# Second expert layer of two experts as products of fp16 halves, with VectorE's order changed around it

**Profile.** How to read it: one execution, slowest core, us unless ns; L and a number is a source line. 1 busy time by engine, 2 the same in 40 slices (tenths; PEclk the granted TensorE clock), 3 DMA queues, 4 the chain that set the end, 5 groups by cost and what they waited for, 6 DMA issues and landing times.

```text
span 186.3 us, 3022 instructions
## 1 busy us (share of the span) xinstructions
PE 177.2 (95%) x1053; PEld 142.1 (76%) x1053; DVE 121.5 (65%) x315; ACT 120.4 (65%) x210; POOL 61.8 (33%) x70
## 2 busy tenths in 40 slices
PE   6799999989999999999999999799999999999992
PEld 6666455447695888899888998688898888889781
DVE  0761989999971996179664179965609441675694
ACT  2346979679994989997953992396695181341240
POOL 7296000658044034038018113521500320505050
PEclk9999999999999999999999999999999999999999
DMA  4899998246992158949979971799690640223635
GB/s 154 281 419 406 377 343 283 67 121 242 260 216 70 32 194 211 270 68 326 260 164 313 268 71 56 268 268 173 176 193 0 216 61 4 28 29 31 145 123 207
DMA packets 30542, 34.43 MB, mean 185 GB/s; under 512 B 9688, under 2 KB 26560, under 8 KB 30528
## 3 DMA queue, kind: packets, MB, share of 16 engines
q1 hardware_dynamic: 26592, 29.78, 54.7%
q0 software_dynamic: 3072, 4.14, 13.2%
q10 hardware_dynamic: 864, 0.33, 0.8%
HBM read 26.94 MB, written 5.26 MB: 173 GB/s over the span
## 4 chain that ended last, share of the span: by engine, by line
PE 63%; DVE 21%; DMA 7%; issue 4%; ACT 2%; SPq 1%; DVEq 0%
PE bank L1165 26%; PE bank L1151 20%; PE bank L1080 4%; DVE conv L865 3%; DMA decay_rows<-decay_t 3%; PE bank L1198 3%; DMA x_sb<-x 2%; PE bank L1189 2%; DMA slots_t<-slots 2%; PE bank L1211 2%; DVE hid L879 2%; PE bank L1199 1%; DVE w L973 1%; PE bank L1179 1%; DVE w1s L850 1%
## 5 line engine op out<-in xcount | busy, mean ns | idle before, releaser
L1165 PE MATMUL bank<-w,hid 128*128 128x256 f32 x256 | 56.8, 379 | 0.0
L1165 PEld LDWEIGHTS bank<-w,hid 128*128 128x128 f32 x256 | 48.1, 190 | 6.7 <-issue 0.5
L1151 PE MATMUL bank<-slots_t,w1s 128*128 128x256 f16 x384 | 44.2, 272 | 1.3 <-DVE eo L947 1.2
L576 ACT ACTIVATE hid<-bank,b,fc_back 128x256 f32<-128x256 f32 x64 | 34.0, 575 | 15.5 <-PE bank L1151 12.9
L1151 PEld LDWEIGHTS bank<-slots_t,w1s 128*128 128x128 f16 x384 | 37.4, 99 | 7.4 <-issue 2.1
L462 POOL DMA_INDIRECT moe_rows<-eo,row_i x16 | 26.0, 1622 | 51.3 <-DVE eo L947 48.7
L441 POOL DMA_INDIRECT slots<-xn_rows,gather_i x16 | 21.0, 1314 | 50.0 <-DMA slots_t<-slots 35.5
L1080 PE MATMUL bank<-xn_t,win 128*128 128x512 f32 x72 | 32.4, 597 | 0.6 <-DVE conv L865 0.6
L865 DVE SCALAR_TENSOR_TENSOR conv<-bank,taps,conv 128x510 f32<-128x510 f32 (+2 forms) x30 | 21.7, 742 | 5.7 <-ACT conv L536 4.9
L1080 PEld LDWEIGHTS bank<-xn_t,win 128*128 128x128 f32 x72 | 13.1, 190 | 14.7 <-issue 14.7
L850 DVE SCALAR_TENSOR_TENSOR w1s<-w,to_half,w1s 128x2048 f16<-128x2048 f32 x8 | 18.8, 2346 | 5.5 <-ACT w1s L511 5.5
(11 more groups left out here) (177 smaller groups left out, 203.9 us busy)
## 6 DMA issues: line engine op xcount, KB each, us to landing
w<-fc_w SPq DMA_DIRECT2D x16, 1024.0 KB, 8.0
decays<-decay_rows SPq DMA_DIRECT2D x4, 512.0 KB, 5.3
x_sb<-x SPq DMA_DIRECT2D x2, 512.0 KB, 5.8
moe_rows<-eo SPq DMA_DIRECT2D x2, 512.0 KB, 12.5
b<-fc_b SPq DMA_DIRECT2D x8, 128.0 KB, 9.2
xn_rows<-xh SPq DMA_DIRECT2D x2, 512.0 KB, 7.2
w<-x SPq DMA_DIRECT2D x1, 1024.0 KB, 5.4
w<-moe_rows SPq DMA_DIRECT2D x4, 256.0 KB, 3.8
```

The costliest lines, as they stand in the source:

```text
L576: A.activation(hid[:, e % 2, f, :], bank[FC1_BANKS[f % NB1]][:, 0:CAP], ACT.Gelu, bias=b1[:, e, f:f + 1], scale=fc1_back[:, e:e + 1]).then ...
L1151: last = T.matmul(dst, w1s[:, e % 2, a, k, f * P:(f + 1) * P], slots_t[:, e % 2, b, k, :], start=(k == 0 and (a, b) == PRODUCTS[0]), stop= ...
L1165: last = T.matmul(dst, hid[:, e % 2, f, rows], w2[:, e % 3, f, :], start=(f == 0), stop=(f == FT - 1))
```

**Timings so far.**

| | before |
|---|---|
| median of 3 runs | 187.93 us (187.55 to 189.18) |
| profiled execution | 187.75 us |
| its span | 186.3 us |
| TensorE matmul busy | 177.2 us, 95% |
| VectorE busy | 121.5 us, 65% |
| ScalarE busy | 120.4 us, 65% |
| GpSimd busy | 61.8 us, 33% |
| granted TensorE clock | full in all 40 slices |
| chain that ended last, by engine | PE 63%, DVE 21%, DMA 7% |
| chain, by line | fc2 (L1165) 26%, fc1 (L1151) 20% |

**Task.**

```python
xn = _layernorm(x, axis=-1)                       # 1024 tokens x 256
# state-space layer: 4 sequences of 256 tokens, 4 heads of 128 channels
z, xBC, dt = split(xn @ W_in.T)
xBC = silu(causal_conv4(xBC)); dt = softplus(dt + dt_bias)
Y = ssd(x * dt, -exp(A_log) * dt, B, C)           # decayed lower-triangular mixing per head
g = (Y + x * D) * silu(z)
s = (g * rsqrt(mean(g * g) + EPS) * norm_w) @ W_out.T
# mixture of experts: 8 experts, top 2, 256 slots each, hidden 1024
h = gelu(einsum('ecd,edh->ech', disp, fc1_w) + fc1_b)
eo = einsum('ech,ehd->ecd', h, fc2_w) + fc2_b
y = sum over both choices of gate * eo[expert, slot]
out = x + s * silu(y)
```

**Modification.** fc2 of experts 5 and 7 takes three fp16 products. For each of the two, ScalarE squares the fc2 weights and later writes their scaled high half; TensorE sums the squares over partitions in the matmul group that serves the fc1 weights; VectorE computes the scales, splits the hidden layer in pairs of tiles, and writes the low half of the weights. The inverse roots of the row means were computed one sequence at a time in steps 3, 4 and 6 and after the last step; now they are computed for two sequences at once, after the rows of expert 5 and after the last step. In step 5 the head sum goes behind `expert_rows`. Buffers of earlier stages are used again for the halves.

```diff
+    SPLIT = (5, 7)
...
+        hids = halves(x_sb[:, :, :].rearrange("p t c -> p (t c)"))
+        w2s = halves(win[:, :, :].rearrange("p k c -> p (k c)")[:, 0:PARTS * FT * DM // 2])
...
+            def square_w2(e):
+                act.wait_ge(w2_loaded[e % 3], 16 * (e // 3 + 1))
+                A.activation(junk2, w2[:, e % 3, :, :].rearrange("p f c -> p (f c)"), ACT.Square,
+                             accum_out=squares2[:, e:e + 1]).then_inc(w2_squared, 1)
+
+            def high_w2(e):
+                act.wait_ge(scales_ready, e + 1)
+                if e > SPLIT[0]:
+                    act.wait_ge(fc2_psum, CH * (e - 1))
+                A.activation(w2s[:, 0, :, :].rearrange("p f c -> p (f c)"),
+                             w2[:, e % 3, :, :].rearrange("p f c -> p (f c)"), ACT.Copy,
+                             scale=to_half2[:, e:e + 1]).then_inc(w2_high, 1)
...
                 if e + 2 < E:
                     high_w1(e + 2)
+                if e + 1 in SPLIT:
+                    high_w2(e + 1)
...
                     bias_rows(e + 1)
+                if e + 2 in SPLIT:
+                    square_w2(e + 2)
                 if e in (3, 5):
                     square_g(e // 2)
...
             def scales(e):
...
+                if e - 1 in SPLIT:
+                    second_scales(e - 1)
                 dve.sem_inc(scales_ready, 1)
+
+            def second_scales(e):
+                one = slice(e, e + 1)
+                link(V.tensor_scalar(exps2[:, one].bitcast(U32), sums2[:, one].bitcast(U32), 24, None,
+                                     ALU.logical_shift_right))
+                step(power(to_half2[:, one], exps2[:, one], -1.0, 77))
+                step(power(hid_scale[:, one], exps[:, one], -1.0, 77 - 5))
+                link(V.tensor_tensor(exp_both[:, one].bitcast(I32), exps[:, one].bitcast(I32),
+                                     exps2[:, one].bitcast(I32), ALU.add))
+                link(power(fc2_back[:, one], exp_both[:, one], 1.0, -149))
+                link(V.tensor_scalar(back_gate[:, :, e], slot_gate[:, :, e], fc2_back[:, one], None, ALU.mult))
+
+            def last_scales():
+                e = E - 1
+                dve.wait_ge(sums_psum, E)
+                V.tensor_scalar(sums2[:, e:E], bank[TRANSPOSED][:, 1:2], TINY, None, ALU.max).then_inc(sums_read, 1)
+                dve.wait_ge(sums_read, E)
+                second_scales(e)
+                dve.sem_inc(scales_ready, 1)
+
+            def split_hidden(e):
+                scale = hid_scale[:, e:e + 1]
+                for f in range(0, FT, 2):
+                    two = hid[:, e % 2, f:f + 2, :]
+                    high, low = hids[:, 0, f:f + 2, :], hids[:, 1, f:f + 2, :]
+                    dve.wait_ge(hid_ready, e * FT + f + 2)
+                    V.tensor_scalar(high, two, scale, None, ALU.mult).then_inc(hid_high, 1)
+                    dve.wait_ge(hid_high, (splits_to(e) - 1) * FT // 2 + f // 2 + 1)
+                    V.scalar_tensor_tensor(low, two, scale, high, ALU.mult, ALU.subtract).then_inc(hid_split, 1)
+
+            def low_w2(e):
+                dve.wait_ge(w2_high, splits_to(e))
+                V.scalar_tensor_tensor(w2s[:, 1, :, :].rearrange("p f c -> p (f c)"),
+                                       w2[:, e % 3, :, :].rearrange("p f c -> p (f c)"), to_half2[:, e:e + 1],
+                                       w2s[:, 0, :, :].rearrange("p f c -> p (f c)"),
+                                       ALU.mult, ALU.subtract).then_inc(w2_split, 1)
...
                 if e + 2 < E:
                     scales(e + 2)
+                elif e == E - 2:
+                    last_scales()
+                if e + 1 in SPLIT:
+                    split_hidden(e + 1)
                 if e in (3, 5):
                     gated(b)
-                if e in (3, 4, 6):
-                    row_scales((e - 2) // 2)
...
-                if e in (2, 3, 5):
+                if e in (2, 3):
                     sum_heads((e - 1) // 2)
+                if e == E - 2:
+                    low_w2(e + 1)
                 expert_rows(e)
+                if e == 4:
+                    low_w2(e + 1)
+                if e == 5:
+                    sum_heads(2)
+                    row_scales(0, 4)
                 if e in (0, 3, 6):
                     scan_mix((e + 1) // 2)
             gated(SEQS - 1)
             sum_heads(SEQS - 1)
-            row_scales(SEQS - 1)
+            row_scales(4, 8)
...
             def weight_squares(e):
-                pe.wait_ge(w1_squared, e + 1)
                 pe.wait_ge(sums_read, e - 1)
+                if e - 1 in SPLIT:
+                    pe.wait_ge(w2_squared, splits_to(e - 1))
+                    last = T.matmul(bank[TRANSPOSED][:, 1:2], ones[:, :], squares2[:, e - 1:e], start=True, stop=True)
+                if e < E:
+                    pe.wait_ge(w1_squared, e + 1)
...
             def fc2(e, h):
...
-                pe.wait_ge(hid_ready, (e + 1) * FT)
+                if e in SPLIT:
+                    pe.wait_ge(w2_split, splits_to(e))
+                else:
+                    pe.wait_ge(hid_ready, (e + 1) * FT)
...
                 for f in range(FT):
-                    last = T.matmul(dst, hid[:, e % 2, f, rows], w2[:, e % 3, f, :], start=(f == 0), stop=(f == FT - 1))
+                    if e in SPLIT:
+                        if f % 2 == 0:
+                            pe.wait_ge(hid_split, (splits_to(e) - 1) * FT // 2 + f // 2 + 1)
+                        for a, b in PRODUCTS:
+                            last = T.matmul(dst, hids[:, a, f, rows], w2s[:, b, f, :],
...
             def row_sums(b):
                 pe.wait_ge(gsum_ready, b + 1)
                 pe.wait_ge(mix_ready, 2 * max(b, 1) + 2)
+                if b == 2:
+                    pe.wait_ge(sums_taken, 1)
...
-                    if e + 2 < E and e != 1:
+                    if e != 1:
                         weight_squares(e + 2)
```

More of the change, by code:

```diff
@@ L133, in layer @@
         squares = sb("squares", [P, EXPERTS])
+        squares2 = sb("squares2", [P, EXPERTS])
+        sums2 = sb("sums2", [P, EXPERTS])
+        exps2 = sb("exps2", [P, EXPERTS])
+        to_half2 = sb("to_half2", [P, EXPERTS])
+        hid_scale = sb("hid_scale", [P, EXPERTS])
+        exp_both = sb("exp_both", [P, EXPERTS])
+        fc2_back = sb("fc2_back", [P, EXPERTS])
+        back_gate = sb("back_gate", [P, CH, EXPERTS])
         sums = sb("sums", [P, EXPERTS])
@@ L146, in layer, with halves @@
             "p (c h l) -> p c h l", c=2, h=HT)
-        s_out = win[:, :, :].rearrange("p k c -> p (k c)")[:, 0:2 * DM].rearrange("p (t c) -> p t c", c=DM)
+        was_conv = conv[:, :, :].rearrange("p j l -> p (j l)")
+        def halves(a):
+            return a.bitcast(F16).rearrange("p (a f c) -> p a f c", a=PARTS, f=FT)
+        hids = halves(x_sb[:, :, :].rearrange("p t c -> p (t c)"))
+        w2s = halves(win[:, :, :].rearrange("p k c -> p (k c)")[:, 0:PARTS * FT * DM // 2])
+        s_out = was_conv[:, 4 * SPAN:5 * SPAN].rearrange("p (t c) -> p t c", c=DM)
+        junk2 = was_conv[:, 5 * SPAN:7 * SPAN].bitcast(F16)
         was_xh = xh[:, :, :, :].rearrange("p t a c -> p (t a c)").bitcast(F32)
@@ L218, in layer @@
         scales_ready = sem("scales_ready")
+        w2_squared = sem("w2_squared")
+        w2_high = sem("w2_high")
+        w2_split = sem("w2_split")
+        hid_high = sem("hid_high")
+        hid_split = sem("hid_split")
         w1_high = sem("w1_high")
@@ L305, in proj_index, with splits_to @@
             return PROJ.index((kind, j)) + 1
+        def splits_to(e):
+            return SPLIT.index(e) + 1
         block = ctx.enter_context(nc.Block())
@@ L838, in scales @@
                 dve.wait_ge(sums_psum, e)
+                if e - 1 in SPLIT:
+                    step(V.tensor_scalar(sums2[:, e - 1:e], bank[TRANSPOSED][:, 1:2], TINY, None, ALU.max))
                 V.tensor_scalar(sums[:, one], bank[TRANSPOSED][:, 0:1], b1_total[:, one], TINY, ALU.add, ALU.max
@@ L841, in scales @@
                 dve.wait_ge(sums_read, e)
+                dve.wait_ge(dve_steps, chained[0])
                 link(V.tensor_scalar(exps[:, one].bitcast(U32), sums[:, one].bitcast(U32), 24, None,
@@ L946, in expert_rows, with row_scales @@
                     dve.wait_ge(fc2_psum, e * CH + h + 1)
-                    V.scalar_tensor_tensor(eo[:, u, h, :], bank[FC1_BANKS[h]][:, 0:DM], slot_gate[:, h, e:e + 1],
+                    gate_now = (back_gate if e in SPLIT else slot_gate)[:, h, e:e + 1]
+                    V.scalar_tensor_tensor(eo[:, u, h, :], bank[FC1_BANKS[h]][:, 0:DM], gate_now,
                                            eo[:, u, h, :], ALU.mult, ALU.add).then_inc(eo_ready, 1)
[L950 to L955, removed]
+            def row_scales(first, end):
+                dve.wait_ge(rows_summed, end)
+                ms, y_, t_ = (rms[:, k, first:end] for k in range(3))
```

(24 more changed lines are left out.)

**Outcome.** The kernel now needs 1.4% less time.

| | before | after |
|---|---|---|
| median in the first comparison | 187.87 us (187.55 to 189.18) | 185.62 us (184.37 to 186.12) |
| ratio, 95% interval | | 0.9859 [0.9815, 0.9903] |
| median in a third comparison, both kernels unchanged | 187.85 us | 184.59 us |
| ratio, 95% interval | | 0.9807 [0.9759, 0.9856] |
| profiled execution, its span | 187.75, 186.3 us | 186.12, 184.6 us |

The kernel became faster by 1.4%, and by 1.9% in the third comparison. In some executions, also of the kernel before, the mean granted TensorE clock is 0.991 of full speed or less and the time 1 to 3 us longer, and the first profile of the changed kernel (186.12 us, 0.991) is such an execution.

A forecast was written before the change was run, and what follows sets the result against it. TensorE was taken to set the time in the expert steps, provided VectorE and ScalarE keep pace. Terms -3.2 (fc2), -0.9 (wait) and +0.3 (row sums) gave about 3.8 us less: 184.1 us, range 182.9 to 186.2.

The forecast's parts named there:

- fc2 cheaper by about 1.6 us per expert: On TensorE, fp32 fc2 of about 7.0 us becomes three fp16 products of about 5.4 us; two experts save about 3.2 us.
- the forecast's own rows: Profile rows before the change: 32 fp32 matmuls of 56.8/256 = 0.222 us, against 48 fp16 ones of 44.2/384 = 0.115 us.
- The wait in step 3, 0.9 of 1.15 us regained: TensorE's wait before expert 5's first products, for expert 3's rows, shrinks by 0.9 us as inverse roots leave step 3.
- the added squares on ScalarE: In step 3, squares of fc2 weights 5, 1.9 us, precede the squares of g that the head sum needs.
- 0.3 us back before the row sums: Sequence 2's row sums wait for sums and roots behind expert 5's rows, costing about 0.3 us.
- 4 to 5 us for the halves of the activations and 2.3 us for the low half of the weights: Estimated added VectorE work: activation halves 4 to 5 us, low half of the weights about 2.3 us per expert.
- The feared way to 189 us: VectorE's halves run long; expert 7's fc2, last mix and scatter wait over 4 us in steps 6, 7; slower: 0.04.
- "The tail is unchanged and starts earlier": The kernel's end after the expert steps was to keep its length and start earlier; no term of its own.
- whether VectorE's last mixing matrices are ready for TensorE: The last sequence's mixing matrices should still be ready just as fc2 of expert 7 ends.
- the 4.89 us that the forecast had for them: VectorE's idle time before expert 6's rows, 4.89 us, which the second split was to about fill.

**Why the prediction was right, and where it was not.**

The forecast was 184.1 us, from a sum of 3.8 us less. The kernel took 185.62 us in the first comparison and 184.59 us when both kernels were run again, so direction and range held, and the first number was 1.5 us over the likeliest case. Below, a mix is one call of `mixed` on TensorE, and the tail is the time from the start of the last mix to VectorE's last operation.

**The main cause.** In the steps of the experts TensorE is the limit, and the change takes work off it while VectorE's new order keeps it from waiting. From the first to the last mix TensorE needed 87.80 us before and 84.10 us after, in both profiles of the changed kernel: 3.70 us, of which the cheaper fc2 of two experts is 3.34 us. Each part alone brings little. With the new order alone the kernel took 187.10 us against 187.88 us, with the fp16 halves alone 187.68 us, and with both 185.62 and 184.59 us. The halves alone keep the old wait of 1.15 us for VectorE's rows on TensorE, add two of 0.60 and 0.72 us, and make the tail 1.0 us longer, which eats most of what the products save.

**fc2 cheaper by about 1.6 us per expert: right.** From its start to the next work an fc2 of 6.91 us (161.67 to 168.58) became one of 5.24 us, 1.67 us less (by the forecast's own rows 7.1 and 5.5 us, where it wrote 7.0 and 5.4; the difference stands). The Trainium skill, page "FP8 and Floating Point Precision", section "TensorE Precision Notes", says that true fp32 takes four passes through the array; three products would then cost three quarters, by estimate 5.2 us, and the trace agrees with 5.24.

**The wait in step 3, 0.9 of 1.15 us regained: a little low.** All of it went; from the start of fc2 of expert 3 to the next fc1 the time fell from 8.23 to 6.93 us, by 1.30 us. As forecast, the added squares on ScalarE held the squares of g, and VectorE waited 0.98 us for them, but the rows still left at 117.47 us and TensorE came for their bank at 118.09.

**0.3 us back before the row sums: the wait right, another cost left out.** The wait is 0.27 us, but the sums of the squares on TensorE were put at nothing: from the start of fc1 of expert 7 to its third tile the time rose from 1.77 to 2.39 us, because the sums of the squares of the fc2 weights stand there as well; in fc1 of expert 5 the same stretch rose from 1.90 to 2.20 us. Together 0.92 us. By luck these terms cancel: -3.34 - 1.30 + 0.92 = -3.72 us, against the -3.8 us of the forecast.

**4 to 5 us for the halves of the activations and 2.3 us for the low half of the weights: right.** The first, which named no row, came out at 4.7 us, four pairs of 0.49 and 0.75 us, from 124.08 to 128.82 us for expert 5; the low half took 2.35 us. The feared way to 189 us, with TensorE waiting over 4 us for the halves, did not come: from the first mix to the last, TensorE's only wait is the 0.27 us.

**"The tail is unchanged and starts earlier": the step that failed.** The tail took 15.67 and 15.61 us in the two profiles of the changed kernel, 15.30 before. The forecast asked whether VectorE's last mixing matrices are ready for TensorE, and they were (done at 165.68 us, last mix at 166.58). It did not follow what stands behind them on VectorE, the first half of expert 7's rows. From the second half of expert 6's rows, which waits for TensorE's fc2, through those matrices to the first half of expert 7's rows VectorE takes 5.93 us in both kernels (160.00 to 165.93, and 159.67 to 165.60), while the fc2 of expert 7 on TensorE beside it became 1.67 us shorter. So these rows now come 0.98 us ahead of the last mix and not 2.65. GpSimd, which waits for them, starts its last scatter 2.20 us after the last mix and not 1.45, and the reload of the summed rows starts 6.0 us after it and not 5.2. The reload is slower, too: its slowest quarter took 4.9 and 4.8 us from issue to landing, 4.1 before. The silu of its third quarter starts 11.7 and 11.6 us after the last mix, 10.2 before, and VectorE's multiplications wait 1.15 and 0.94 us for it. Only 0.37 and 0.31 us of that reach the end: VectorE's addition behind them took 1.59 us before, beside additions on GpSimd (from 179.13 us for 2.50 us), and takes 0.69 us now that it starts when GpSimd is done.

The splits are not what did this. They did more than fill the 4.89 us that the forecast had for them: the first half of expert 6's fc2 was ready near 156 us, and VectorE took up its rows at 158.53. But the last scatter of expert 6 landed 3.73 us after its start, at 165.4 us, before the first rows of expert 7 were done (166.1 us). That landing is next in line: with expert 7's first rows taken ahead of the matrices, its scatter did wait for it, and the reload started 5.5 us after the last mix; but its slowest quarter took 5.5 us, the silu of the third quarter still started 11.7 us after the last mix, and the tail stayed at 15.69 us. With expert 6's first rows taken early as well, the reload started no sooner (5.4 us), its slowest quarter took 4.8 us, that silu started after 10.5 us, and the tail was 15.40 us; that kernel took 184.52 us beside 184.59 us. With expert 7 back in fp32 the tail was 15.33 us.

What makes the reload slower stays open. In all five profiles with expert 7 in halves a DMA packet of instructions (16 KB, about 1.0 us) falls into the reload, and its slowest quarter took 4.8 to 5.5 us; in the three without, no packet of that size falls there, and it took 4.1 to 4.3 us. No run moves that packet, so it is not shown to be the cause.

**What the forecast did not have at all: the clock of the prologue.** In the first profile after, eight products of a projection, from 11.5 us on, took 5.00 us where they took 3.53 before, at a granted clock of 0.58 of full speed over the stretch from 11 to 15 us (0.50, the lower of the two levels, 1.2 GHz, for most of it), and the first mix came 1.7 us late. TensorE's instructions there are the same in both kernels. Of 30 later executions of the kernel before, 21 had a mean clock of 0.997 or above and took 187.48 to 188.12 us, and nine had 0.991 or less and took 189.25 to 191.15 us; no trace of those nine shows where in the kernel the clock was lower. The second time the changed kernel ran, every execution had 0.995 or above, and its profile has the first mix at 80.88 us against 80.78 before. So the drop belongs to the execution and not to the change. The Trainium skill, page "TensorE: Matmul & The Clock Gate", section "What's actually happening", says that the window in which the chip judges TensorE's activity runs free of the kernel's start, and that the number of slow matmuls at the start of the same kernel therefore differs from run to run. Here the clock was full up to 10 us and fell only then; that one execution has the drop and another not would be a difference of the same kind, but no run here shows the window itself.

At full clock the forecast is therefore off by 0.5 us: 184.59 us against 184.1. About 0.3 us of it is the tail, and 0.1 us that 3.70 us and not 3.8 came off between the mixes. What else varies is open: one execution of the changed kernel at full clock took 185.57 us, a microsecond more than its neighbours, and no trace of it exists.

**What to carry to other kernels.**

Work taken off the limiting engine is worth its time only if the engine that pays for it still delivers on time. Here VectorE's operations ahead of each result on which TensorE waits decided whether 3.3 us came through or, at full clock, 0.3 us, so cost both engines step by step, and try the parts together and apart. When the limiting engine gets faster, look for a chain on another engine beside it that keeps its length: it can come to end last, as VectorE's 5.93 us from expert 6's rows to expert 7's did here. When one wait on a chain is removed, expect the next one close behind, and read from the trace which one ended last before naming it. And when a single comparison of a few executions misses by a microsecond, compare the starts of an event that the change cannot touch before looking for a cause in the change.

**What the runs showed of the hardware.**

A drop of the granted TensorE clock in the prologue (0.50 from 11 to 14 us in the one profile that shows it) costs about 1.6 us, and executions with a mean clock of 0.991 or less were nine of 30 of an unchanged kernel. How busy TensorE was just before does not tell them apart: 2.60 of the 3 us from 8 to 11 in the profile with the drop, and in the profiles without it 2.53 us for the kernel before, 2.60 us for the halves alone and 2.15 us with expert 7's rows early.

Two scatters of 128 rows, both ready before GpSimd is done with the first, start 1.85 us apart (159.86 and 161.71 us in the first profile after), though the first is busy for 1.55 us, and the second lands 3.7 us after its start. A chain over two experts, where the second expert's scatter waits for the first's landing, with a reload behind it took 18.6 us from the rows of expert 6 at 159.69 us to silu at 178.25 us, in the kernel with the halves alone.

VectorE's addition of 128x512 fp32 elements took 1.59 us beside an addition on GpSimd (kernel before, 180.58 us) and 0.69 us after it had ended (changed kernel, 179.85 us).
